# Half of the last layer's DMA copies issued by GpSimd instead of SyncE

### Which function is being tuned?

```python
def wsilu(x):
    xh = x.astype(jnp.float16)
    idx = jnp.clip(jnp.searchsorted(_BK, xh, side='left') - 1, 0, _A.shape[0] - 1)
    quad = _A[idx] * xh * xh + _B[idx] * xh + _C[idx]
    return jnp.where(xh < _BK[0], 0.0, jnp.where(xh >= _BK[-1], xh, quad))

h = wsilu(conv1x1(x, dc0_w, dc0_b))
h = conv1x1(depthwise3x3(h, dc2_w, dc2_b), dc3_w, dc3_b)
out = h + x
f = wsilu(conv1x1(out, ffn0_w, ffn0_b))
f1, f2 = jnp.split(f, 2, axis=1)
out = conv1x1(f1 + f2, ffn2_w, ffn2_b) + out
out = (out + x) * quant_step
```

### What was edited?

SyncE issues copies 0 and 1 of each of the units 3 to 5, GpSimd copies 2 and 3, from its own loop at the end of its program. Each unit has one semaphore for each issuer, and the engines that use the copies wait for both.

```diff
             else:
-                engine.wait_ge(S[f"rep_in{u - DMA_REP}"], 4 * 16)
+                engine.wait_ge(S[f"rep_in{u - DMA_REP}"], 2 * 16)
+                engine.wait_ge(S[f"rep_soft{u - DMA_REP}"], 2 * 16)
...
             for u in range(DMA_REP, UNITS):
                 sp.wait_ge(S["xh_ready"], u)
-                for j in range(4):
+                for j in (0, 1):
                     sp.dma_start(xrep_dma[u - DMA_REP][:, j, :],
                                  xh[32 * j:32 * j + 32, u, :].unsqueeze(1).to_broadcast([32, 4, CW])
                                  ).then_inc(S[f"rep_in{u - DMA_REP}"], 16)
...
+            for u in range(DMA_REP, UNITS):
+                pool.wait_ge(S["xh_ready"], u)
+                for j in (2, 3):
+                    pool.dma_start(xrep_dma[u - DMA_REP][:, j, :],
+                                   xh[32 * j:32 * j + 32, u, :].unsqueeze(1).to_broadcast([32, 4, CW])
+                                   ).then_inc(S[f"rep_soft{u - DMA_REP}"], 16)
```

More of the change, by code:

```diff
@@ L405, in program @@
             bc_mm inv_mask wv_ready pair_ready v_mm mixed
-            h_mm xh_ready rep_in0 rep_in1 rep_in2 rep_mm rep_act rep_dve mask_set sign_set a_mm t1_ready b_mm t3_ready c_mm f_ready
+            h_mm xh_ready rep_in0 rep_in1 rep_in2 rep_soft0 rep_soft1 rep_soft2 rep_mm rep_act rep_dve mask_set sign_set a_mm t1_ready b_mm t3_ready c_mm f_ready
             d2_mm x4_ready x5_ready c_clear seeded xh_dve f2_mm out_sums y_done out_done""".split()
```

### Where does the old version spend its time?

The page is one execution under the profiler, slowest core; times in us unless marked ns, Lnnn a source line. Parts: engine busy times, 40 slices in busy tenths (PEclk is TensorE's granted clock), DMA queues, the critical chain, the costliest instruction groups (busy, mean ns, idle before and its releaser), DMA issues.

```text
span 141.8 us, 3652 instructions; the slowest of 8 cores (140.0 to 141.8 us)
## 1 busy us (share of the span) xinstructions
PE 126.2 (89%) x1544; PEld 71.0 (50%) x1544; DVE 86.1 (61%) x209; ACT 71.7 (51%) x145; POOL 26.9 (19%) x42
## 2 busy tenths in 40 slices
PE   6996698998888799999998969999898979999980
PEld 3553476666434344445445856424467666445430
DVE  6379933084920066695965461774895962889951
ACT  4547860065364669795864444542211931965500
POOL 8737700000000000000001890100392006000000
PEclk9999999999999999999999999999999999999999
DMA  4899940000000000000000000000000000355001
GB/s 124 172 293 318 334 134 5 0 5 2 2 0 5 0 0 0 0 0 0 0 5 0 5 0 5 0 0 5 0 0 0 7 0 5 79 127 121 23 0 57
DMA packets 4943, 6.48 MB, mean 46 GB/s; under 512 B 944, under 2 KB 3776, under 8 KB 4928
## 3 DMA queue, kind: packets, MB, share of 16 engines
q1 hardware_dynamic: 4752, 6.24, 15.8%
q10 hardware_dynamic: 176, 0.02, 0.1%
HBM read 4.85 MB, written 0.20 MB: 36 GB/s over the span
## 4 chain that ended last, share of the span: by engine, by line
PE 74%; DVE 13%; ACT 6%; issue 3%; DMA 2%; DVEq 0%; ACTq 0%
PE psum L700 24%; PE psum L923 7%; PE psum L518 4%; PE psum L881 3%; PE psum L826 3%; PE psum L530 2%; PE psum L779 2%; PE psum L912 2%; PE psum L638 2%; PE psum L931 2%; PE psum L1019 2%; PE psum L524 2%; PE psum L968 2%; PE psum L805 2%; DMA qk_weights<-qk 2%
## 5 line engine op out<-in xcount | busy, mean ns | idle before, releaser
L700 PE MATMUL psum<-keys_and_wv_then_pairs,w_w 128*64 128x392 f32 (+4 forms) x144 | 25.5, 506 | 1.3 <-DVE keys_and_wv_then_pairs L1208 1.1
L700 PEld LDWEIGHTS psum<-keys_and_wv_then_pairs,w_w 128*64 128x64 f32 x144 | 11.6, 135 | 14.5 <-issue 11.6
L474 POOL TENSOR_SCALAR map_c<-keys_and_wv_then_pairs,vectors 32x392 f32<-32x392 f32 (+1 forms) x8 | 6.9, 864 | 61.3 <-DVE keys_and_wv_then_pairs L1245 60.6
L530 PE MATMUL psum<-idle_zeros 128*128 128x256 bf16 x86 | 13.8, 297 | 1.1 <-DVE table_warmer L1073 1.1
L923 PE MATMUL psum<-reached,act_tables 128*32 128x392 f16 (+2 forms) x288 | 12.5, 306 | 0.8 <-ACT argument L1638 0.8
L700 PE MATMUL psum<-keys_and_wv_then_pairs,w_dw 128*64 128x336 f32 (+2 forms) x48 | 8.6, 506 | 2.2 <-DVE keys_and_wv_then_pairs L1179 1.1
L530 PEld LDWEIGHTS psum<-idle_zeros 128*128 128x128 bf16 x86 | 7.8, 105 | 5.2 <-issue 2.8
L1231 DVE TENSOR_SCALAR keys_and_wv_then_pairs<-psum,vectors 64x392 f32<-64x392 f32 (+5 forms) x15 | 8.2, 548 | 2.3 <-PE psum L700 2.2
L1564 ACT ACTIVATE keys_and_wv_then_pairs<-psum,vectors 64x392 f32<-64x392 f32 (+5 forms) x15 | 7.8, 517 | 2.9 <-PE psum L700 2.7
L923 PEld LDWEIGHTS psum<-reached,act_tables 128*32 128x32 f16 x288 | 6.2, 95 | 6.0 <-DVE reached L1377 2.3
L1578 ACT ACTIVATE keys_and_wv_then_pairs<-psum 64x392 f32<-64x392 f32 (+5 forms) x15 | 6.5, 435 | 4.4 <-PE psum L700 4.2
(11 more groups left out here) (207 smaller groups left out, 232.8 us busy)
## 6 DMA issues: line engine op xcount, KB each, us to landing
weighted<-argument SPq DMA_DIRECT2D x12, 98.0 KB, 2.4
w_l<-pack_l SPq DMA_DIRECT2D x1, 704.0 KB, 10.0
w_dw<-pack_dw SPq DMA_DIRECT2D x2, 256.0 KB, 7.6
w_gate<-pack_gate SPq DMA_DIRECT2D x1, 464.0 KB, 7.1
x_windows<-xw SPq DMA_DIRECT2D x2, 196.0 KB, 2.6
x_parity<-xp SPq DMA_DIRECT2D x1, 392.0 KB, 5.3
near_products<-xq SPq DMA_DIRECT2D x1, 392.0 KB, 6.2
w_w<-pack_w SPq DMA_DIRECT2D x2, 192.0 KB, 7.5
```

Of the source, the lines that this page charges most:

```text
L474: nc.gpsimd.tensor_scalar(inner(PC, r0, nr)[at:at + 32], src[:, first:first + nr, 1 + q:1 + q + SIDE - 1:2], V[lanes, VCOL["vb"]:VCOL["vb" ...
L530: nc.tensor.matmul(psum[:, bk, 0:IDLE], zeros[:, 0:128], zeros[:, :], start=True, stop=True)
L700: mm = nc.tensor.matmul(psum[MAIN[h], bk, 0:n * SIDE], w[:, x, h, :], maps[h][:, span(h, first, n, entries), x:x + SIDE], start=(x == 0 an ...
```

### What were the times without the change?

| what | before |
|---|---|
| median of 3 runs | 143.42 us (143.35 to 143.6) |
| profiled execution, its own time | 143.58 us |
| its span, slowest core | 141.8 us |
| spans of the 8 cores | 140.0 to 141.8 us |
| PE busy | 126.2 us (89%) |
| VectorE (DVE) busy | 86.1 us (61%) |
| ScalarE (ACT) busy | 71.7 us (51%) |
| GpSimd (POOL) busy | 26.9 us (19%) |
| copies by DMA | 12 transfers of 98.0 KB, median 2.4 us to landing |

### Faster or slower?

Run time stayed within half a per cent, down by 0.41%.

The changed kernel takes 142.9 us (median of 9 runs, 142.57 to 143.47) against 143.47 us of the kernel before (143.21 to 143.65): a ratio of 0.9959, 95% interval 0.9942 to 0.9977. It is faster by 0.4%, about 0.6 us; 0.6 us slower was forecast, with 143.0 us as the lower end of the range.

A forecast was written before the change was run, and what follows sets the result against it. The prediction took the VectorE-TensorE loop over the last three units, without slack, as the bound. Leaning to a slow GpSimd issue that delays the first unit, it summed 143.42 + 0.6 = 144.0 us, range 143.0 to 145.7.

The forecast's parts named there:

- Where the time is decided: Last layer's last three activation units: VectorE and TensorE run as a loop, turns about 3.3 us apart, little idle.
- at most the two waits, 0.4 us: VectorE's two short waits for copies in that loop, 0.4 us together, the most that fewer SyncE issues can win.
- the way named for the other side: GpSimd issues as fast as SyncE, both waits vanish: 143.42 - 0.4 = 143.0 us; faster by over 0.2%, chance 0.20.
- the term of 0.6 us in the sum: Added for GpSimd's issues making the first unit's copies late, which shifts the whole loop: 143.42 + 0.6 us.
- the slow bound: GpSimd issue priced as SyncE's slowest, 1.5 us with 3.4 us to landing: first unit's second copy at 125.9 us.
- 0.5 us late: First unit's copy from GpSimd lands at 125.9 us if its issue is as slow as SyncE's slowest.
- The later two units have their arguments early enough to hide it: At the second and third of the three units, GpSimd's slower issue is hidden; no size given.
- The rival: VectorE's three fp16 mask writes, 1.70 us from 122.23, hold GpSimd's issue up: 145.6 us, chance 0.2.

### Why was the prediction wrong?

The forecast was 144.0 us, 0.6 us slower; the kernel took 142.9 us and is 0.57 us faster.

The main cause of the gain: in the kernel before SyncE alone issued the twelve DMA copies of the last three units, at about 0.60 us each, and that decided when a unit's copies landed. With GpSimd issuing two of each four at the same time, the three units' last copies land 0.29, 0.20 and 0.90 us earlier, VectorE's waits ahead of the first and third unit go, and the loop that VectorE and TensorE work over these units is 0.48 us shorter (mean of eight cores), in a kernel that went from 143.47 to 142.9 us. That it is the second issuer was shown by two kernels: with all copies issued by GpSimd alone it took 143.84 us, 0.37% more than the kernel before beside it, and with SyncE alone and only the two semaphores of the change 143.55 us, no change.

The two waits had different sources. At the first unit it was four issues in a row, 2.52 to 2.58 us on every core. At the third it came with one long issue of SyncE: before, there was no wait on the two cores where that issue took 1.23 and 1.29 us, 0.14 to 0.23 us on the four where it took 1.43 to 1.51 us, and 0.61 and 0.64 us on the two where it took 1.91 and 2.02 us. With half of the issues gone SyncE was done 1.3 to 2.0 us before the time, counted from ScalarE's start on the first unit's argument, at which the long one had begun.

- Where the time is decided: right. The prediction put it into the loop of VectorE and TensorE over the last three units, with two short waits as all that could be won. Both went.
- What it can win, "at most the two waits, 0.4 us": a little too small. The waits were read on one core; there the third unit's was 0.17 us, on two other cores it was over 0.6 us. In the mean of eight cores the three units gave 0.25 + 0.31 - 0.09 = 0.47 us, and the time 0.57 us. The sum took nothing off for these waits; they stood only in the way named for the other side.
- What a GpSimd issue costs, the term of 0.6 us in the sum: this is the step that failed. No row of the kernel before had one, the prediction bounded it by SyncE's median and its slowest issue, 0.6 and 1.5 us, and leant to the slow bound or beyond. It measured 0.66 us at the median and 0.93 us at most, and landed after 2.4 us at best, as SyncE's did. The first unit's last copy landed 4.05 us after SyncE's first issue, near the middle of the 3.0 to 4.9 us that the two bounds gave: the forecast of "0.5 us late" became 0.29 us early. The slow bound was SyncE's one long issue, which no issue of GpSimd in the change came near, and the lean had only the thought behind it that GpSimd builds its transfers in software.
- "The later two units have their arguments early enough to hide it": right for the third. At the second unit a small wait came up (0.28 us on the slowest core, and a step longer by 0.09 us in the mean): VectorE now arrives 0.25 us sooner, and the last copy, on every core the second of GpSimd's two, only 0.20 us sooner.
- The rival, that VectorE's fp16 mask writes hold GpSimd's issues up, with a chance of 0.2 and 145.6 us: the hold is real, and its price was far too high. Of GpSimd's six issues on each core the second and the fourth were long, 0.92 to 0.93 us and 0.78 to 0.87 us, and both ended 0.12 us after the end of the mask set that VectorE had begun just after them, on all eight cores. The first took 0.77 to 0.78 us with no mask set beside it, the other three 0.54 to 0.56 us. On the slowest core:

```profile
121.95 0.93 POOL L513 DMA_DIRECT2D weighted<-argument  x1
122.13 0.63 DVE L1385 TENSOR_SCALAR reached<-argument_copies,vectors 128x1568 f16<-128x1568 f16 x1
...
124.98 0.79 POOL L513 DMA_DIRECT2D weighted<-argument  x1
125.03 0.62 DVE L1385 TENSOR_SCALAR reached<-weighted,vectors 128x1568 f16<-128x1568 f16 x1
```

  So an issue waits for one mask set and not for all three: 0.23 to 0.39 us, not 1.7 us. The first hold cost the loop next to nothing, as the first unit's masks start 4.80 us after ScalarE began the first unit's argument, against 4.76 us in a kernel that left half of the copies out of the loop, so that none came late. The second lies on the copy that lands last for the second unit, and is long enough to account for the 0.17 us by which the step to that unit is longer than in the same kernel (3.35 against 3.18 us); that was not tested by itself. The Trainium skill, "SBUF — State Buffer", in its section "SBUF: two separate sides", says that GpSimd can't write descriptors while VectorE runs in a two-port mode. The trace agrees in that these 16 issues ended only after the mask set; it doesn't show which mode the mask writes use.
- The way named for the other side, that GpSimd issues as fast as SyncE and both waits vanish, at 143.0 us, is close to what happened: both waits went, though two issues in six were held up and a new wait came at the second unit. It had been given 0.20.

The Trainium skill, "Perfetto Trace Analysis", in its section "DMA Optimizations", advises balancing transfers across the engines that can issue them where the issuing is the bottleneck rather than the DMA engines. The trace before had the sign for it: SyncE issued the first unit's four without a gap, in 2.52 us, while the DMA engines' busy share was 0.38 between 120.9 and 125.4 us of its slowest core. Between 126 and 128 us, when later units' copies are under way, it was 0.67, and after the change it is 0.89 there.

### What carries over to other kernels?

When a consumer waits for several small transfers that one engine issues in a row, count issues: number times issue time, against the landing time. An idle second issuer is worth trying even if its issue is a little dearer, if it takes a share of every batch. In this kernel it paid only when all batches were split: splitting the first alone moved the wait to the next (143.73 us, no gain), and splitting the last alone let its transfers in between those of the batch that was needed first, and cost 0.9% (144.62 us). Look also at what runs beside the second issuer: here VectorE's mask sets lengthened two of GpSimd's six issues.

### What did the runs show of the hardware?

- Transfers from two issuers delay one another. With GpSimd issuing two copies of the last unit alone, among SyncE's of the unit ahead, that unit's last copy landed 9.41 us after ScalarE began the first unit's argument, against 8.21 us before; with GpSimd held back until SyncE had issued all of that unit, 8.22 us.
- A GpSimd issue and a VectorE mask set (fp16, 1,568 elements a partition, 0.62 to 0.63 us) wait for one another. In the same kernel, without the hold, GpSimd's first issue took 1.11 and 1.12 us on the two cores where the mask set began up to 0.36 us after it, and ended 0.12 us after that mask set. On the six other cores, where the mask set began 0.37 to 0.42 us after it, the issue took 0.77 to 0.78 us, and the mask set 0.72 to 0.77 us.
- GpSimd's queue moves the same bytes in a third of the packets (48 a transfer, against 144 on SyncE's), and that alone won nothing.
- SyncE's issue of 1.50 us in the kernel before began at 128.71 us, and in that stretch, 128.7 to 130.0 us, the DMA queue for instructions moved a packet of 0.02 MB. On all eight cores of that kernel such a packet lay beside the long issue. It can't be the whole cause: with GpSimd issuing for the last unit alone SyncE had an issue of 1.06 to 1.48 us on every core, over before that queue moved its packet. The cause stays open.
- Not all of a shorter loop comes out in the time. The kernel in which GpSimd issued for the last unit alone and was held back had a loop shorter by 0.27 us and took as long as before. Its device time exceeded the span of its slowest core by 2.17 us (mean over its runs), against 1.80 us in the kernel before on the same chip; with the first unit alone split it was 2.04 us, with the last alone and nothing held back 2.03 us, after the full change 1.94 us, with GpSimd alone 1.84 us, and 1.79 us in both kernels that left all issues to SyncE. So it is larger in the four kernels with two issuers; why, and whether two issuers cost something outside the span, stays open. In the profile of that kernel the last output transfer also took 2.5 us to land, against 2.1 us before (means of 8 cores).
- With all issues on GpSimd the program ended 0.75 us after its output had landed, against 0.39 to 0.40 us in all the others.
